# Loading the residual input one chunk earlier in the last stage of an attention block with a quantised linear layer

## The chip, the cores and the metric

The program runs on one core of one Trainium2 chip. The metric is the device time of one execution in microseconds (us).

## The reference

A transformer layer over x of 4 x 2048 tokens by 512, all in float32:

```python
x = x + attn(layernorm(x))        # 16 heads of 32, scores with a band of +0.1 near the diagonal, out @ Wo.T + bo
x = x + ffn(layernorm(x))         # one 512 x 512 linear layer
# ffn: both operands are quantised in blocks of 32 along the row:
scales = max(abs(block)) / 7.5    # q = nearest value of a 6-bit grid to block / scale
out = (xq * xs) @ (wq * ws).T + bias
```

## The kernel before

The 8192 tokens are cut into 16 chunks of 512 (`NCH`), a chunk into four tiles of 128 (`TT`). The kernel has two parts. `project` normalises x, makes q, k and v, and stores x + bo as `xb_d`. `attend_and_finish` computes attention for 64 units (`NU`), and then finishes the chunks one after the other; the change is in this last stage, from about 3800 us on.

Each engine has a written-out order of its own there, and semaphores tie them. For chunk c it does the following.

- SyncE (`block.sync`, the queue SP) issues three kinds of loads: `load_o(c)` (L614, 1 MB of attention output from `o_d`), `load_rec(c)` (L619, four loads of 256 KB in which each row of the reciprocal softmax sums is repeated over 32 partitions, from `rec_d`), and `load_xb(c)` (L629, 1 MB of x + bo). An instruction of this queue that waits holds back all behind it.
- GpSimd (POOL) waits for both, multiplies output by reciprocals in four operations (L1138), and, after ScalarE has made the high parts (`o_highs`, L904 to L908), makes the low parts in four more (L1142). Then it issues the store of chunk c - 3, a DMA that adds to what `out_y` holds (L1129).
- TensorE multiplies high and low parts by Wo (`out_part`, L795), into the banks of `ps_r`. VectorE adds x + bo (`residual`, L1012) and takes the moments (`norm_factors`).
- ScalarE takes the root (`normalise`, L897) and writes the normalised tile (L901); VectorE quantises it (L984 to L997). TensorE turns it (`turn_x`, L825) and multiplies it by the linear layer's weights (`linear`, L842).
- VectorE adds the sum (`last_sum`, L1028), in between the steps of quantising the next chunk. The last of the four is the end of chunk c, and counts `res_ready` up to 4(c + 1).

The orders of the loops are these (iteration c):

```python
# TensorE, L860:  out_project(c + 1, (0, 1)); turn_x(c); out_project(c + 1, (2, 3)); linear(c)
# ScalarE, L932:  high(c); o_highs(c + 2); normalise(c + 1)
# VectorE:        residual(c + 1, ..); low(c); norm_factors(c + 1); quantise(c + 1) with last_sum(c, ..) between
# SyncE, L697:    load_o(c + 2); load_rec(c + 2); load_xb(c + 2) if 1 <= c < 14
```

`x1` has three buffers, so `load_xb(c)` waits until chunk c - 3 has ended (`at_least(sp, res_ready, TT * (c - 2))`, L630). The waits in `load_o(c)` and `load_rec(c)` are for the low parts and the products of chunk c - 2.

Of the kernel before, what the change touches and what calls it, by code (L numbers as in the profile page):

```python
# [20 lines left out]
NCH = B * S // CH  # L21
# [20 lines left out]
def at_least(eng, sem, value):  # L42

    if isinstance(value, int) and value <= 0:
        return
    eng.wait_ge(sem, value)
# [378 lines left out]
def attend_and_finish(nc, sem, ident, band_f, q_hi_d, q_lo_d, k_hi_d, k_lo_d, v_d, xb_d, wo_hi_d, wo_lo_d, wd_hi_d,  # L425
# [108 lines left out]
    with ctx:  # L534
# [40 lines left out]
        def _(sp):  # L575
# [24 lines left out]
            def store_sum(unit):  # L600
                sp.wait_ge(sum_copied, unit + 1)
                sp.dma_start(sum_d[unit], sum_st[::HD, :]).then_inc(sum_out, 16)

            def load_den(g):
                sp.wait_ge(sum_out, 16 * QC * (g + 1))
                sp.dma_start(den[:], keys_of(sum_d, g)).then_inc(den_loaded, 16)

            def store_rec(g):
                sp.wait_ge(den_inverted, g + 1)
                sp.dma_start(keys_of(rec_d, g), rec[:]).then_inc(rec_out, 16)  # L610
# [3 lines left out]
            def load_o(c):  # L614
                at_least(sp, o_split, NHG * (1 if c == 1 else c - 1))
                sp.wait_ge(o_out, 16 * ((NHG - 1) * NCH + c + 1))
                sp.dma_start(o_raw(c)[:], o_by_chunk[c]).then_inc(o_in[c % 2], 16)

            def load_rec(c, gs=range(NHG)):  # L619
                at_least(sp, o_scaled, NHG * (1 if c == 1 else c - 1))  # L620
                if c == 2:
                    for n in range(CHAINS):
                        sp.wait_ge(merged[n], 16 * MERGES[n] * NU)
                sp.wait_ge(rec_out, 16 * (NG - QC + c // QC + 1))
                for g in gs:
                    sp.dma_start(o_rec(c)[:, g, :],
                                 rec_d[g * NCH + c].unsqueeze(1).to_broadcast([HG, HD, CH])).then_inc(rec_in[c % 2], 16)

            def load_xb(c):  # L629
                at_least(sp, res_ready, TT * (c - 2))  # L630
                sp.dma_start(x1[c % 3], xb_d[c]).then_inc(xb_in[c % 3], 16)
# [65 lines left out]
            for c in range(NCH):  # L697
                if c + 2 < NCH:
                    load_o(c + 2)
                    load_rec(c + 2)  # L700
                if 1 <= c < NCH - 2:
                    load_xb(c + 2)
                if c == 1:
                    store_sum(NU - 1)
                    load_den(NG - 1)
                if c == 3:
                    store_rec(NG - 1)
# [466 lines left out]
```

## Time and profile before

| | |
|---|---|
| median of 3 runs | 4214.98 us (4212.55 to 4217.68) |
| the profiled execution | 4214.98 us, of which the span from first to last instruction is 4213.2 us |
| TensorE busy | 4050.1 us (96%) |
| VectorE busy | 3354.1 us (80%) |
| GpSimd busy | 3022.6 us (72%) |
| ScalarE busy | 2408.7 us (57%) |
| granted TensorE clock, mean | 0.983 of full speed |

The busy shares are averages over stages with different limits. A transfer does not count as busy time of the engine that issues it; its landing is seen where another engine stops waiting.

### The profile page before, as it was taken

How to read it: one execution, taken by the hardware profiler on the slowest of the kernel's cores; microseconds unless marked ns; L12 is line 12 of the kernel's file. 1: busy time of each engine (PE TensorE's matmuls, PEld its weight loads, DVE VectorE, ACT ScalarE, POOL GpSimd, SP SyncE). 2: the span in 40 equal slices, each digit the busy share in tenths (PEclk: the TensorE clock that was granted, in tenths of full speed). 3: DMA queues.
4: the chain of work that ended last, by engine and by line, in shares of the span. 5: the costliest groups of instructions: out<-in, count | busy, mean ns of one | idle time of the engine just before them, and what ended most of it. 6: DMA issues, size and time to landing. Idle time of an engine off the chain costs nothing.

```text
span 4213.2 us, 60010 instructions
## 1 busy us (share of the span) xinstructions
PE 4050.1 (96%) x21328; PEld 2544.6 (60%) x21328; DVE 3354.1 (80%) x5630; ACT 2408.7 (57%) x4651; POOL 3022.6 (72%) x1118
## 2 busy tenths in 40 slices
PE   7999979999999999999999999999999999977998
PEld 6888855555555555555555555555555555536787
DVE  5444429888988888888888888888888888856887
ACT  2222213667676766666676666767676767652232
POOL 2111114889899888889898988888888888973552
PEclk9999987999999999999999999999999999998999
DMA  7878765999999999999999999999999999976665
GB/s 259 244 239 238 236 181 107 191 206 187 209 185 215 192 190 199 191 204 190 208 186 206 184 212 188 200 199 192 203 193 207 185 212 186 209 163 183 165 184 106
DMA packets 292263, 825.06 MB, mean 196 GB/s; under 512 B 28832, under 2 KB 95392, under 8 KB 229536
## 3 DMA queue, kind: packets, MB, share of 16 engines
q0 software_dynamic: 72960, 486.57, 58.7%
q1 hardware_dynamic: 219040, 335.09, 28.5%
q8 instruction: 152, 2.49, 0.2%
q14 instruction: 111, 0.91, 0.1%
HBM read 211.82 MB, written 156.24 MB: 87 GB/s over the span
## 4 chain that ended last, share of the span: by engine, by line
PE 65%; DVE 12%; ACT 3%; DMA 3%; POOL 1%; issue 1%; SPq 0%; POOLq 0%; ACTq 0%; DVEq 0%
PE ps_a L766 20%; PE ps_a L752 20%; PE ps_b L733 17%; DVE part_max L946 8%; PE ps_b L795 4%; ACT p_sb L922 3%; PE ps_b L842 3%; DVE p_sb L973 2%; PE ps_b L775 1%; POOL pair L1116 1%; DMA o_first<-o_d 1%; DMA q_st<-shift 1%; PE ps_a L825 1%; DMA pair<-pair 1%; DMA pair<-rec_d 0%
## 5 line engine op out<-in xcount | busy, mean ns | idle before, releaser
L946 DVE TENSOR_REDUCE part_max<-ps_b 128x1 f32<-128x512 f32 x4096 | 2512.3, 678 | 383.6 <-PE ps_b L733 383.3
L1116 POOL TENSOR_TENSOR pair<-p_sb 128x2048 f32<-128x2048 f32 x512 | 2456.0, 4817 | 121.0 <-ACT p_sb L922 117.2
L922 ACT ACTIVATE p_sb<-ps_a 128x512 f32<-128x512 f32 x4096 | 2085.3, 614 | 771.3 <-PE ps_a L752 767.1
L752 PE MATMUL ps_a<-q_st,k_st 97*128 97x512 f32 x4096 | 1686.1, 413 | 24.1 <-ACT p_sb L922 18.5
L733 PE MATMUL ps_b<-k_st,q_st 96*128 96x512 f32 x4096 | 1643.8, 405 | 29.8 <-POOL k_st L1096 29.6
L752 PEld LDWEIGHTS ps_a<-q_st,k_st 97*128 97x128 f32 x4096 | 773.8, 189 | 664.2 <-issue 424.6
L766 PE MATMUL ps_a<-p_sb,v_sb 128*32 128x512 f32 x8192 | 987.3, 599 | 31.9 <-DVE p_sb L973 18.7
L733 PEld LDWEIGHTS ps_b<-k_st,q_st 96*128 96x128 f32 x4096 | 787.1, 192 | 201.0 <-DVE part_max L946 36.1
L766 PEld LDWEIGHTS ps_a<-p_sb,v_sb 128*32 128x32 f32 x8192 | 223.8, 109 | 512.6 <-ACT p_sb L922 322.8
L1121 POOL DMA_DIRECT2D pair<-pair x384 | 332.5, 866 | 220.0 <-POOL pair L1116 170.2
L174 POOL TENSOR_TENSOR xb<-xin,bo_row 128x2048 f32<-128x2048 f32 x16 | 74.8, 4677 | 430.1 <-DMA xin<-in_x 419.7
L313 DVE SCALAR_TENSOR_TENSOR s_lo<-ps_p,bias,s_hi 128x512 fp32r<-128x512 f32 x128 | 95.9, 750 | 176.8 <-ACT s_hi L358 176.8
L358 ACT ACTIVATE s_hi<-ps_p,bias 128x512 fp32r<-128x512 f32 x128 | 88.2, 689 | 249.6 <-PE ps_p L409 199.0
L973 DVE TENSOR_TENSOR p_sb<-p_sb,band_f 128x520 f32<-128x520 f32 (+2 forms) x352 | 219.9, 652 | 5.7 <-ACT p_sb L922 5.7
L409 PE MATMUL ps_p<-x_hi,w_hi 128*128 128x512 f32 x512 | 204.1, 399 | 8.3 <-DVE x_lo L298 8.2
L409 PE MATMUL ps_p<-x_hi,w_lo 128*128 128x512 f32 x512 | 201.2, 393 | 0.0
L409 PE MATMUL ps_p<-x_lo,w_hi 128*128 128x512 f32 x512 | 199.6, 390 | 0.0
L795 PE MATMUL ps_b<-k_st 128*128 128x512 f32 x384 | 139.8, 405 | 19.6 <-DVE pair L1028 19.6
L842 PE MATMUL ps_b<-k_st 128*128 128x512 f32 x512 | 157.7, 389 | 0.2 <-DVE q_st L1004 0.2
L323 DVE TENSOR_TENSOR v_st<-ps_p,bv_row 128x512 f32<-128x512 f32 x64 | 44.2, 692 | 119.4 <-PE ps_p L409 119.4
L795 PE MATMUL ps_b<-k_st,q_st 128*128 128x512 f32 x384 | 134.6, 398 | 0.4 <-DVE p_sb L1012 0.4
L893 ACT ACTIVATE k_st<-ps_a 128x512 fp32r<-128x512 f32 x64 | 33.4, 604 | 160.7 <-PE ps_a L825 160.7
(97 smaller groups left out, 2404.6 us busy)
## 6 DMA issues: line engine op xcount, KB each, us to landing
pair<-pair POOLq DMA_DIRECT2D x448, 1024.0 KB, 8.7
q_st<-q_hi_d SPq DMA_DIRECT2D x128, 256.0 KB, 7.2
k_st<-k_hi_d SPq DMA_DIRECT2D x128, 256.0 KB, 11.6
xin<-in_x SPq DMA_DIRECT2D x16, 1024.0 KB, 8.4
xb_d<-xb SPq DMA_DIRECT2D x16, 1024.0 KB, 5.1
q_hi_d<-s_hi SPq DMA_DIRECT2D x64, 256.0 KB, 6.5
q_lo_d<-s_lo SPq DMA_DIRECT2D x64, 256.0 KB, 7.3
k_hi_d<-s_hi SPq DMA_DIRECT2D x64, 256.0 KB, 2.7
```

Of the source, the lines that this page charges most:

```text
L313: nc.vector.scalar_tensor_tensor(out=s_lo[:, n % RING], in0=ps_p[:, n % RING], scalar=bias[:, n // NHG, n % NHG:n % NHG + 1], in1=f32(s_hi ...
L409: last = nc.tensor.matmul(ps_p[:, n % RING], lhs, rhs, start=(k == 0 and j == 0), stop=(k == KB - 1 and j == 2))
L733: nc.tensor.matmul(ps_m[:, bank, :], q_st[0:ROWS, unit % RING_Q, h, t * P:(t + 1) * P], k_st[0:ROWS, g % 2, n, h, :], start=True, stop=Tru ...
L752: nc.tensor.matmul(ps_s[:, (HG * s + h) % RING_S, :], k_st[0:ROWS + 1, unit // QC % 2, kt // TT, h, kt % TT * P:(kt % TT + 1) * P], q_st[0 ...
L766: last = nc.tensor.matmul(ps_a[h * HD:(h + 1) * HD, RING_S, :], v_sb[:, kt, h * HD:(h + 1) * HD], p_sb[:, s % SLOTS, h, :], start=(kt == 0 ...
L795: last = nc.tensor.matmul(ps_r[:, t, :], lhs, rhs, start=(k == 0 and j == 0), stop=(k == NHG - 1 and j == 2))
L842: last = nc.tensor.matmul(ps_r[:, t, :], lhs, rhs, start=(k == 0 and j == 0), stop=(k == KB - 1 and j == 2))
L922: nc.scalar.activation(p_sb[:, s % SLOTS, h, :], ps_s[:, (HG * s + h) % RING_S, :], ACT.Exp, scale=SCALE).then_inc(p_ready, 1)
L946: nc.vector.tensor_reduce(part_max[:, unit % 2, col, n:n + 1], ps_m[:, max_place(unit, j) % RING_M, :], AX.X, ALU.max).then_inc(max_taken, 1)
L973: nc.vector.tensor_tensor(view, view, factor, ALU.mult).then_inc(banded, 1)
L1116: nc.gpsimd.tensor_tensor(pair[:, m % PAIR_RING], p_sb[:, s % SLOTS], p_sb[:, (s + 1) % SLOTS], ALU.add).then_inc(paired, 1)
L1121: pool.dma_start(pair[:, m % PAIR_RING], pair[:, (m - CHAINS) % PAIR_RING], accum_op=ALU.add).then_inc(merged[n % CHAINS], 16)
```

## The change

The load of x + bo stands one iteration earlier in SyncE's loop: chunk 3 in iteration 0, chunk 15 in iteration 12. The wait inside `load_xb` is unchanged.

```diff
                 if c + 2 < NCH:
                     load_o(c + 2)
                     load_rec(c + 2)
-                if 1 <= c < NCH - 2:
-                    load_xb(c + 2)
+                if c + 3 < NCH:
+                    load_xb(c + 3)
                 if c == 1:
                     store_sum(NU - 1)
                     load_den(NG - 1)
```

## Rows read from the trace of the kernel before

**Rows 1.** The page, chain that ended last, shares by engine.

```profile
PE 65%; DVE 12%; ACT 3%; DMA 3%; POOL 1%; issue 1%; SPq 0%; POOLq 0%; ACTq 0%; DVEq 0%
```

**Rows 2.** The chain in order of time, last stage: start us, us, what.

```profile
4114.91 5.45 PE ps_b L795 x24
...
4127.57 10.88 PE ps_b L842 x48
4138.45 5.44 PE ps_b L795 x24
...
4167.42 1.75 PE ps_a L825 x16
```

**Rows 3.** Waits of the SP queue from 3840 us: total us, times, longest.

```profile
SPq L631 <- DVE pair L1028: 217.4, 13, 22.0
```

**Rows 4.** SP's timeline, last stage: start us, us, engine, line, operation.

```profile
3819.34 0.91 SPq L617 DMA_DIRECT2D o_first<-o_d  x1
...
3851.31 0.35 SPq L631 DMA_DIRECT2D p_sb<-xb_d  x1
...
3856.65 0.38 SPq L617 DMA_DIRECT2D p_sb<-o_d  x1
...
4096.16 0.33 SPq L631 DMA_DIRECT2D p_sb<-xb_d  x1
4096.60 0.38 SPq L617 DMA_DIRECT2D p_sb<-o_d  x1
...
4118.47 0.33 SPq L631 DMA_DIRECT2D p_sb<-xb_d  x1
4118.91 0.38 SPq L617 DMA_DIRECT2D o_first<-o_d  x1
```

**Rows 5.** GpSimd's timeline; in brackets the idle time before and its releaser.

```profile
3832.66 4.93 POOL L1138 TENSOR_TENSOR p_sb<-p_sb,pair 128x512 f32<-128x512 f32 x4 [22.86 <-DMA pair<-rec_d]
...
3881.12 5.04 POOL L1138 TENSOR_TENSOR p_sb<-p_sb,pair 128x512 f32<-128x512 f32 x4 [20.23 <-DMA pair<-rec_d]
...
4105.41 1.23 POOL L1129 DMA_DIRECT2D out_y<-pair  x1
4120.04 5.04 POOL L1138 TENSOR_TENSOR p_sb<-p_sb,pair 128x512 f32<-128x512 f32 x4 [13.39 <-DMA pair<-rec_d]
```

**Rows 6.** ScalarE's timeline.

```profile
3838.16 0.28 ACT L897 ACTIVATE std<-mom,eps 128x4 f32<-128x4 f32 x1
...
4106.44 0.30 ACT L897 ACTIVATE std<-mom,eps 128x4 f32<-128x4 f32 x1 [5.00 <-DVE mom L102]
...
4125.11 0.64 ACT L908 ACTIVATE k_st<-p_sb 128x512 fp32r<-128x512 f32 x1 [0.63 <-POOL p_sb L1138]
4131.04 0.30 ACT L897 ACTIVATE std<-mom,eps 128x4 f32<-128x4 f32 x1 [5.29 <-DVE mom L102]
```

**Rows 7.** VectorE's timeline, the last sums of chunks 0 and 11.

```profile
3850.60 0.68 DVE L1028 TENSOR_TENSOR pair<-ps_b,p_sb 128x512 f32<-128x512 f32 x1
...
4117.76 0.68 DVE L1028 TENSOR_TENSOR pair<-ps_b,p_sb 128x512 f32<-128x512 f32 x1
```

**Rows 8.** DMA queues in 4096:4107 (first row), 4107:4120 (two), 4126:4130, 4100:4104: packets, MB, share of 16 engines.

```profile
q1 hardware_dynamic: 851, 2.46, 61.6%
...
q0 software_dynamic: 528, 1.05, 49.7%
q1 hardware_dynamic: 354, 0.73, 16.2%
...
q1 hardware_dynamic: 203, 0.41, 26.2%
...
DMA packets 575, 1.21 MB, mean 302 GB/s; under 512 B 31, under 2 KB 31, under 8 KB 561
```

**Rows 9.** All issues of L617 (`load_o`), time from issue to landing.

```profile
DMA to landing us min/median/max: 5.6/8.2/36.0
```

**Rows 10.** Window: its length, each engine's busy us (count), granted clock, DMA share, GB/s.

```profile
3830.00:3860.00 30.00, 16.82 (x71) 13.91 (x72) 19.27 (x26) 10.25 (x18) 22.57 (x17) 0.72 0.30 109
```

## The prediction

> **What bounds the kernel now.** I read the page first, for the chain that ended last: 65% of it is TensorE [rows 1]. The change touches only SyncE's loop in the last stage, so I followed the chain in order of time there. It is an unbroken line of TensorE work: `out_project(13, ..)` starts at 4114.91, the same step for chunk 14 at 4138.45 [rows 2]. So an undisturbed chunk takes 23.5 us, and TensorE sets it. Then I asked the waits of the SP queue, since that is what is reordered. There is one large one: `load_xb` waits for the last sum, 13 times, 217.4 us in all [rows 3]. Last I laid the timelines of SP, GpSimd, ScalarE and VectorE side by side from 4096 to 4143 us, to see what stands behind that wait and who needs it when [rows 4 to 7].
>
> Call E(c) the end of chunk c, that is, its fourth last sum. `load_xb(c + 3)` needs E(c). The trace has E(11) at about 4118.44 (4117.76 + 0.68, [rows 7]) and `load_xb(14)` at 4118.47 [rows 4]. The load of x + bo thus goes out at the first moment its buffer is free. Right behind it, at 4118.91, goes `load_o(15)` [rows 4], whose own waits were over long before.
>
> **What the change does to the queue.** Before, the order is O3 R3 X3 O4 R4 X4 ...; after, it is X3 O3 R3 X4 O4 R4 ... (O, R and X for the loads of output, reciprocals and x + bo). X(c + 3) has the same wait as before, E(c), and was already issued on the spot. It gains nothing. But O(c + 3) and its four R loads now stand behind the wait for E(c), where before they stood behind the one for E(c - 1). They are issued one whole chunk later, for chunks 3 to 15, 13 times. The first goes from 3819.34 to just after 3851.31, where X3 goes out now [rows 4].
>
> The other things moved past a wait are cheap. The store of the last sums and the load of its denominators (iteration 1) wait for E(1), not E(0). Their reciprocal is taken on VectorE behind iteration 2, a chunk later, and is first needed for R12. They stand ahead of O4, though: X3 went out at 3851.31 and O4 at 3856.65, 5.34 us later, while the usual gap is 0.44 us (4096.16 to 4096.60) [rows 4]. That puts 4.9 us on the path, once.
>
> **Who needs the late loads.** ScalarE's order is `high(c)`, `o_highs(c + 2)`, `normalise(c + 1)`. `o_highs(c + 2)` waits for GpSimd's products, which wait for O and R of chunk c + 2. If they are late, the root for chunk c + 1 is late, although its moments are there, and with it the quantising of c + 1 on VectorE, in which the last sums of chunk c sit. So E(c) comes to hang on loads that are issued at E(c - 1): a loop of one chunk's length. Its terms:
>
> 1. From the end E(c - 1) to the issue of O(c + 2): 0.44 us [rows 4].
> 2. From there to GpSimd's start. Before, for chunk 14, it is 4096.60 to 4120.04, 23.4 us [rows 4, 5]. Of this a part is a collision with the add-store, issued at 4105.41 [rows 5]. Up to 4107 the loads' queue moved 851 packets, and 354 after it, while the store's queue moved 528 [rows 8]. With the store not there (4126:4130) the loads' tail moved 203 packets in 4 us, 50.8 per us [rows 8]. 354 at this rate are 7.0 us, not 13. The landing would be at about 4114, and GpSimd would start under 1 us later: 18.2 us from the issue, an estimate. In the new order the add-store goes out 5 us behind the products and the next loads some 13 us behind them, so the store is nearly done by then, and I take 18.2. The bounds are 17 and 24.5, the latter for chunk 4 (3856.65 to 3881.12, [rows 4, 5]).
> 3. From GpSimd's start through four products and the last high part to the root. The trace has this late case once, for chunk 2: 3832.66 to 3838.16, 5.5 us [rows 5, 6]. It is between 5.5 and 9.6 if VectorE's two-input operations stretch the products; VectorE is idle then, so 5.5.
> 4. From the root to E: 4106.44 to 4118.44 is 12.0 us; in the late case 3838.16 to 3851.28 is 13.1 [rows 6, 7]. I take 12.3.
>
> The sum is 0.44 + 18.2 + 5.5 + 12.3 = 36.4 us per chunk in place of 23.5. The rest of a chunk's work is hidden: TensorE needs 23.5 of 36.4 us, and the moments are ready some 11 us behind E(c - 1), the root waits till 24. TensorE will stand idle some 13 us per chunk, and its granted clock falls after such gaps (0.72 in 3830:3860 with 16.8 us busy of 30, [rows 10]); that slack covers it, as long as no more than half the work runs at half clock.
>
> E(0), which no late load touches, stays at 3851.3. Then E(13) = 3851.3 + 13 x 36.4 + 4.9 = 4329.4. Chunk 15 is the last with loads; from here the end runs as before, 4213.2 - 4167.4 = 45.8 us from `turn_x(14)` [rows 2], which starts at E(13) now, since its input is ready just before. The span is 4375; with the 1.8 us around it (4214.98 - 4213.2) the time is **4377 us**, +3.8%. The profiled execution is itself the median of the runs shown. A difference under 0.2% (8 us) can't be told from none in this kernel.
>
> **One rule weighed.** The tail of the R loads moves at 26.2% of 16 engines, 4.2 engines [rows 8]; it is slow for that. The Trainium skill ("DMA: Bandwidth & Descriptors", section "Anatomy of one DMA") puts a DMA at about 2 us plus its bytes at 436 GB/s; for the 3 MB that is 9.2 us, and the sum by it would be 4255. The same page ("Why a DMA increments its semaphore by 16 and not by 1") says that a DMA uses as many engines as divide the outermost dimension of both sides; that is 4 here (four heads), and with that rule the trace agrees.
>
> **Rivals.**
>
> - *The add-store still collides with the R loads.* Then term 2 is 23.4, a chunk is 41.6, and the time 3851.3 + 13 x 41.6 + 4.9 + 45.8 + 1.8 = 4445. For it: it does so now. Against: the spacing above. Chance 0.12.
> - *The three loads land at the speed of X and O.* The 302 GB/s of 4100:4104 [rows 8] gives 10.4 us for 3.15 MB, with 1 us on each side 11.9 from the issue of O; a chunk takes 30.1 and the time is 4295. For it: R loads may be slow now only since they queue behind older ones. Against: 26.2%. Chance 0.06.
> - *Only TensorE's own need counts.* The loop is then two chunks long: 0.44 + 18.2 + 5.0 + 1.3 to the first low part, and 29.7 from `out_project` to E, that is 54.6, or 27.3 per chunk, and about 4256. ScalarE's order speaks against it. Chance 0.03.
> - *Not slower.* The lead is enough after all. The root for chunk 13 was taken at 4131.04, with the last high part of chunk 14 done at 4125.75, 5.3 us ahead [rows 6]. In the new order, O and R would have to be there 4131.04 - 4118.47 - 0.44 - 5.5 = 6.6 us from the issue. O alone takes 8.2 at the median, 5.6 at best [rows 9]. At up to 6.6 us the time stays at 4215, and the most that an earlier X could give back is 1 us or so. Chance 0.04, of which 0.01 is a gain by something I don't see.
>
> **Numbers.** The forecast has 0.75: 4377. Terms 2 to 4 at their low ends (17, 5.5, 12.0) give 35.0 and 4358; at 19.5 and 13.1 they give 38.5 and 4404. The colliding case reaches 4445, so the range is 4350 to 4450. It leaves out the three fast cases and little more. Slower has 0.96, same 0.03, faster 0.01.
>
> **What the profile would show.** SP's timeline: X, O, R in one burst behind each last sum, about 36 us apart from 3851 on. GpSimd: its products start some 18 us behind O, with idle time put down to the `rec_d` load in both kinds of chunk. ScalarE: the root right behind the last `o_highs`, idle before it on GpSimd's products, as at 3838.16. TensorE: idle over 10 us per chunk, a lower clock from 3850 to 4330. Everything before 3850 us is as it was. It would be wrong if the spacing of the issues is above 40 (collision), near 30 (R loads not slow by themselves), or if the root is not what waits.

## The result and the profile after

The changed kernel takes 4373.16 us at the median of four runs (4372.11 to 4378.46), against 4214.42 us (4212.55 to 4217.68): 1.0379 times the time, with a 95% interval of 1.0361 to 1.0396. The profiled execution has a span of 4373.3 us. The forecast was 4377 us. One later execution of the kernel before, among the twelve beside four of the experiments, took 8089.64 us and is left out of every ratio.

The page first: the busy line, and the chain that ended last by engine, which answers to [rows 1].

```profile
PE 4084.8 (93%) x21328; PEld 2568.6 (59%) x21328; DVE 3331.9 (76%) x5630; ACT 2411.5 (55%) x4651; POOL 3002.9 (69%) x1118
...
PE 56%; DVE 14%; DMA 7%; ACT 3%; issue 2%; POOL 2%; SPq 1%; POOLq 0%; ACTq 0%
```

TensorE's part of the chain fell from 65% to 56%, that of the transfers rose from 3% to 7%. The SP queue's timeline, last stage, answers to [rows 4].

```profile
3847.87 0.34 SPq L631 DMA_DIRECT2D p_sb<-xb_d  x1
3848.31 1.94 SPq L617 DMA_DIRECT2D o_first<-o_d  x1
...
3884.00 0.33 SPq L631 DMA_DIRECT2D p_sb<-xb_d  x1
...
3889.12 0.38 SPq L617 DMA_DIRECT2D p_sb<-o_d  x1
...
3922.68 0.33 SPq L631 DMA_DIRECT2D p_sb<-xb_d  x1
...
4215.80 0.33 SPq L631 DMA_DIRECT2D p_sb<-xb_d  x1
4216.24 0.38 SPq L617 DMA_DIRECT2D o_first<-o_d  x1
...
4252.60 0.33 SPq L631 DMA_DIRECT2D p_sb<-xb_d  x1
...
4288.90 0.33 SPq L631 DMA_DIRECT2D p_sb<-xb_d  x1
```

`load_xb` still goes out the moment a chunk ends, and `load_o` right behind it. From the end of chunk 0 (3847.87) to that of chunk 12 (4288.90) it is 441.0 us, 36.75 per chunk. Before, an undisturbed chunk took TensorE's 23.5 us [rows 2], and the mean of the same twelve was 24.3 us (3851.31 to 4143.07), since chunks 2, 4 and 6 took 28 to 29 us. One such chunk in the timelines of GpSimd, ScalarE (two rows) and VectorE (three), for [rows 5 to 7]:

```profile
4235.09 4.92 POOL L1138 TENSOR_TENSOR o_first<-o_first,k_st 128x512 f32<-128x512 f32 x4 [25.79 <-DMA k_st<-rec_d]
...
4240.05 0.63 ACT L908 ACTIVATE q_st<-o_first 128x512 fp32r<-128x512 f32 x1 [0.59 <-POOL o_first L1138]
4240.58 0.28 ACT L897 ACTIVATE std<-mom,eps 128x4 f32<-128x4 f32 x1
...
4226.20 0.16 DVE L102 SCALAR_TENSOR_TENSOR mom<-mom 128x4 f32<-128x4 f32 x1
4240.90 0.18 DVE L1019 RECIPROCAL rstd<-std 128x4 f32<-128x4 f32 x1 [14.53 <-ACT std L897]
...
4251.89 0.68 DVE L1028 TENSOR_TENSOR pair<-ps_b,p_sb 128x512 f32<-128x512 f32 x1
```

The moments of the next chunk are there at 4226.4. The root is taken at 4240.58, directly behind the last high part, and VectorE stood idle 14.5 us for it. The waits from 3840 us on say the same in sums (total us, times, longest), and the window of one chunk and that of the whole stage show what is left of TensorE (columns as in [rows 10]):

```profile
DVE rstd L1019 <- ACT std L897: 189.3, 14, 16.1
POOL o_first L1138 <- DMA k_st<-rec_d: 179.7, 7, 27.0
...
POOL p_sb L1138 <- DMA pair<-rec_d: 155.5, 6, 27.6
...
4218.00:4254.40 36.40, 25.77 (x107) 20.81 (x106) 18.55 (x32) 7.05 (x12) 11.03 (x9) 0.81 0.42 112
3850.00:4330.00 480.00, 341.75 (x1470) 278.83 (x1469) 251.54 (x422) 101.29 (x172) 144.56 (x118) 0.83 0.43 115
```

TensorE idles 10.6 us of 36.4, at a granted clock of 0.81. In the kernel before, the wait for the root is not among the larger waits at all.

### The profile page after: what moved, and what is told of

Same layout as the page of the kernel before. It is cut to its first block, busy times and chain, and to the rows that moved or that the text cites. A ratio compares the mean times of both kernels' runs of the same rounds, so it can differ in the third digit from the quotient of the medians.

```text
span 4373.3 us, 60010 instructions
## 1 busy us (share of the span) xinstructions
PE 4084.8 (93%) x21328; PEld 2568.6 (59%) x21328; DVE 3331.9 (76%) x5630; ACT 2411.5 (55%) x4651; POOL 3002.9 (69%) x1118
## 3 DMA queue, kind: packets, MB, share of 16 engines
q1 hardware_dynamic: 219040, 335.09, 27.3%
## 4 chain that ended last, share of the span: by engine, by line
PE 56%; DVE 14%; DMA 7%; ACT 3%; issue 2%; POOL 2%; SPq 1%; POOLq 0%; ACTq 0%
PE ps_a L766 19%; PE ps_a L752 19%; PE ps_b L733 17%; DVE part_max L946 9%; ACT p_sb L922 2%; DVE p_sb L973 2%; DMA k_st<-rec_d 2%; DMA pair<-rec_d 2%; PE ps_b L775 1%; SPq L626 1%; DVE pair L1028 1%; DMA o_first<-o_d 1%; POOL p_sb L1138 1%; POOL o_first L1138 1%; DVE peak L984 1%
## 5 line engine op out<-in xcount | busy, mean ns | idle before, releaser
L752 PE MATMUL ps_a<-q_st,k_st 97*128 97x512 f32 x4096 | 1686.5, 413 | 20.1 <-ACT p_sb L922 16.7
L766 PE MATMUL ps_a<-p_sb,v_sb 128*32 128x512 f32 x8192 | 989.6, 600 | 32.7 <-DVE p_sb L973 21.0
L795 PE MATMUL ps_b<-k_st 128*128 128x512 f32 x384 | 154.4, 446 | 77.4 <-DVE pair L1028 77.4
L795 PE MATMUL ps_b<-k_st,q_st 128*128 128x512 f32 x384 | 152.4, 447 | 73.9 <-DVE pair L1028 73.9
L1138 POOL TENSOR_TENSOR o_first<-o_first,k_st 128x512 f32<-128x512 f32 x28 | 34.5, 1255 | 179.7 <-DMA k_st<-rec_d 179.7
L842 PE MATMUL ps_b<-k_st 128*128 128x512 f32 x512 | 157.7, 389 | 0.0
```

The lines of the kernel that those rows point to most:

```text
L752: nc.tensor.matmul(ps_s[:, (HG * s + h) % RING_S, :], k_st[0:ROWS + 1, unit // QC % 2, kt // TT, h, kt % TT * P:(kt % TT + 1) * P], q_st[0 ...
L766: last = nc.tensor.matmul(ps_a[h * HD:(h + 1) * HD, RING_S, :], v_sb[:, kt, h * HD:(h + 1) * HD], p_sb[:, s % SLOTS, h, :], start=(kt == 0 ...
L795: last = nc.tensor.matmul(ps_r[:, t, :], lhs, rhs, start=(k == 0 and j == 0), stop=(k == NHG - 1 and j == 2))
L842: last = nc.tensor.matmul(ps_r[:, t, :], lhs, rhs, start=(k == 0 and j == 0), stop=(k == KB - 1 and j == 2))
L1138: nc.gpsimd.tensor_tensor(o_raw(c)[:, g, :], o_raw(c)[:, g, :], o_rec(c)[:, g, :], ALU.mult).then_inc(o_scaled, 1)
```

## The experiments

Two edits recur. **Root first** turns ScalarE's order round. **Reciprocals on 16** cuts the four reciprocal loads of a chunk by head and not by group of heads; bytes, row length and number stay.

```diff
-                if c + 2 < NCH:
-                    o_highs(c + 2)
                 if c + 1 < NCH:
                     normalise(c + 1)
+                if c + 2 < NCH:
+                    o_highs(c + 2)
```

```diff
-                for g in gs:
-                    sp.dma_start(o_rec(c)[:, g, :],
-                                 rec_d[g * NCH + c].unsqueeze(1).to_broadcast([HG, HD, CH])).then_inc(rec_in[c % 2], 16)
+                for h in gs:
+                    sp.dma_start(o_rec(c)[h * HD:(h + 1) * HD],
+                                 rec_by_chunk[c, h].unsqueeze(0).to_broadcast([HD, NHG, CH])).then_inc(rec_in[c % 2], 16)
```

**Changed kernel, root first.**

> The changed kernel, with ScalarE's order in the last stage turned round: the root and normalised tile of chunk c + 1 ahead of the high parts of chunk c + 2. Theory (ScalarE's order closes a loop of one chunk, 36.8 us as measured): the loop is then two chunks long, from the end of c over 0.44 + 18.5 us of loads, 5 of products, 1.3 to the first low part, and 29.7 on TensorE and VectorE to the end of c + 2, so 27.5 us per chunk, or up to 30.5 where the add-store collides with the loads; time 4255 to 4295. Rival (late loads cost by themselves, whoever waits for them, for example by TensorE's lower clock or by the DMA queues): the chunks stay at 36 to 37 us, time 4365 to 4380.

4311.4 us, ratio 1.0226 (1.0197 to 1.0254). The waits for the root are gone, and a chunk takes less than 36.75: two chunk ends in the SP queue, with the add-store and the products of chunk 8 on GpSimd between them.

```profile
3993.54 0.33 SPq L631 DMA_DIRECT2D p_sb<-xb_d  x1
3993.98 0.38 SPq L617 DMA_DIRECT2D p_sb<-o_d  x1
...
4058.96 0.33 SPq L631 DMA_DIRECT2D p_sb<-xb_d  x1
...
3995.24 1.28 POOL L1129 DMA_DIRECT2D out_y<-pair  x1
4018.34 6.97 POOL L1138 TENSOR_TENSOR p_sb<-p_sb,pair 128x512 f32<-128x512 f32 x4 [21.83 <-DMA pair<-rec_d]
```

65.4 us for two chunks, 32.7 each. The direction is the theory's, the price is not: the time is above the 4295 us expected at most. The add-store now goes out 1.3 us behind the output load, and the loads take 24.4 us instead of 18.4; the products take 7.0 us beside a busy VectorE. The run does not isolate ScalarE's order, though, as the same edit on the kernel before shows below.

**Changed kernel, reciprocals on 16.**

> The changed kernel, with the four reciprocal loads of a chunk cut by head (32 partitions each, outermost 32 on both sides) in place of by group of heads (outermost 4); same bytes, same row length of 2 KB, same number of loads. Theory (the loads are late since they run on 4 of 16 engines): they run on all, the three loads land some 11 us behind the issue of the output load and not 18.5, a chunk takes 0.44 + 11 + 5.5 + 12 = 29 us, time about 4273 (4255 to 4290). Rival (rows of 2 KB or repeated reads of one source row are slow by themselves): no change, 4373. The queue's share in the tail, 26% before, decides as well.

4287.75 us, ratio 1.0173 (1.0149 to 1.0197). Two chunk ends and the start of the products between them, then the loads' queue near the end of its burst: in 4054:4060 of this run, and in 4226:4230 of the changed kernel without the edit.

```profile
4047.11 0.35 SPq L632 DMA_DIRECT2D p_sb<-xb_d  x1
...
4078.27 0.35 SPq L632 DMA_DIRECT2D p_sb<-xb_d  x1
...
4060.65 5.03 POOL L1139 TENSOR_TENSOR p_sb<-p_sb,pair 128x512 f32<-128x512 f32 x4 [20.05 <-DMA pair<-rec_d]
...
q1 hardware_dynamic: 643, 1.16, 90.1%
...
q1 hardware_dynamic: 203, 0.40, 26.2%
```

The output load goes out 0.45 us after the chunk's end, so the loads take 13.1 us (4047.56 to 4060.65), and a chunk 31.2 us. At the end of the burst the queue is at 90.1% of the engines and not 26.2%. It moves 107 packets per us, some of them still the output's, and not 51: twice as many and not four times. A packet now holds its engine about 0.13 us and not 0.08 (an estimate from share, window and packets), and no run shows why. The loads got 5.3 us shorter and the chunk 5.6 us: in the changed kernel the landing of these loads is on the path about one to one.

**Changed kernel, both edits.**

> The changed kernel with both edits. Theory: the loop of two chunks is 0.44 + 11.5 + 5.5 + 1.3 + 29 = 47.7 us, 23.9 per chunk, next to TensorE's 23.5, so the whole loss goes: 4210 to 4225. Rival (a part of the loss is in something else that the change did, the later x + bo or the moved store of the last sums): over 4240.

4269.33 us, ratio 1.0129 (1.0105 to 1.0153). That is over 4240, the rival's side. The chain in order of time shows what is on the path:

```profile
4032.38 14.08 DMA pair<-rec_d
4046.61 9.05 POOL p_sb L1139 x4
4055.66 1.24 POOL q_st L1143
4057.03 7.30 PE ps_b L796 x24
```

It is still the late loads, with the products stretched from 4.9 to 9.05 us. The theory expected the whole loss to go, and 1.29% of it is left. As the same edits on the kernel before show below, about half of that is the price of the root-first order itself (0.65%), and the other half is still the change's.

**Six chunks late.** The changed order for chunks 3 to 8 only.

```diff
-                if 1 <= c < NCH - 2:
+                if c < 6:
+                    load_xb(c + 3)
+                if 6 < c < NCH - 2:
                     load_xb(c + 2)
```

> The changed order for chunks 3 to 8 only; from then on the order of before. Theory (each chunk whose loads go out a chunk late costs the same): 6 of 13 chunks at 36.8 us and the rest at 23.5, so 6 x 13.2 + 2 - 3.4 = 78 us over before, time about 4292. Rival (the loss sits in the start of the stage, with the denominators' load, or builds up): near 4373 or near 4240.

4284.26 us, ratio 1.0164 (1.0139 to 1.0188): 70 us over its own runs of before (4214.53), 11.6 us per late chunk, against 159 / 13 = 12.2 for the whole change. The time expected was about 4292. The ends of chunks in the SP queue, around the switch:

```profile
4031.56 0.33 SPq L631 DMA_DIRECT2D p_sb<-xb_d  x1
...
4069.14 0.35 SPq L631 DMA_DIRECT2D p_sb<-xb_d  x1
...
4091.02 0.35 SPq L631 DMA_DIRECT2D p_sb<-xb_d  x1
...
4116.41 0.35 SPq L631 DMA_DIRECT2D p_sb<-xb_d  x1
```

37.6 us for the last late one, then 21.9 and 25.4. The loss comes per chunk and ends at once with its cause.

**The kernel before, root first.**

> The kernel before, with ScalarE's order turned round (root of c + 1 ahead of the high parts of c + 2). Theory: in the steady part the root had 5.3 us to spare, so nothing there; only at the start, where chunk 2 was late, TensorE's 14.7 us of idling ahead of out_project(2) shrink by the 4.4 us between the first low part (3838.8) and the last sum it waited for (3843.2). 4208 to 4213, a fifth of a per cent at most. Rival (the order costs in every chunk, before as well): under 4195.

4263.25 us, ratio 1.0103 (1.0086 to 1.012). The expectation was wrong, in sign too. The low parts of two neighbouring chunks on GpSimd:

```profile
4062.75 7.09 POOL L1142 TENSOR_TENSOR q_st<-p_sb,k_st 128x512 fp32r<-128x512 f32 x4 [14.21 <-ACT k_st L908]
...
4087.37 9.20 POOL L1142 TENSOR_TENSOR k_st<-o_first,q_st 128x512 fp32r<-128x512 f32 x4 [10.45 <-ACT q_st L908]
```

Now the high parts are late. GpSimd waits 14.2 us for them, makes the low parts beside VectorE's quantising (7 to 9 us and not 5), and TensorE waits for the low parts. The order that makes the root wait keeps the high parts early; in the kernel before it is the right one.

**The kernel before, reciprocals on 16.**

> The kernel before, with the reciprocal loads on all engines. Theory: the loads have a chunk's lead and TensorE sets the pace, so in the steady part nothing; at the start the reciprocals of chunk 2 land some 10 us sooner and the 14.7 us idling shrinks to 5 or less: 4203 to 4208. Rival (the loads' landing times matter in every chunk): under 4190.

4186.18 us, ratio 0.9925 (0.9911 to 0.9939); a second time 4187.7 us, 0.9924 (0.9911 to 0.9936). Chunks run at 23.5 us on the mean from chunk 1 on. More came back than was expected, since two starts were too slow, not one. From the last issue of GpSimd's L1102, near the end of attention (at 3808.9 before and 3791.1 here), to the end the kernel took 404.3 us and takes 391.5. The other 17.8 us lie ahead of it. Part of them is scatter: over the profiles this issue falls between 3800.6 and 3810.9 with the loads cut by group, and between 3787.9 and 3796.6 with the loads cut by head. The gain itself shows in the last unit of attention, where before the products of chunk 1 waited for their load behind reciprocals:

```profile
3724.08 7.11 SPq L626 DMA_DIRECT2D k_st<-rec_d  x1
3731.80 4.30 SPq L617 DMA_DIRECT2D o_first<-o_d  x1
...
DVE o_first L1034 <- DMA o_first<-o_d: 36.1, 1, 36.1
```

(The SP queue and the waits of the kernel before.) With the edit these issues take 1.25 and 0.38 us, and this wait is no longer among the largest.

**The kernel before, both edits.**

> The kernel before, with both edits. Theory: TensorE's idling at the start of the stage goes, 10 to 15 us: 4198 to 4205; the steady part stays at 23.5 us a chunk. Rival (products of chunk c + 2 now fall on VectorE's two-input operations, 9 us and not 5, and hold up the quantising): no gain or a loss against 4214.

4247.5 us, ratio 1.0065 (1.0046 to 1.0084): the rival. With these runs the change can be priced under each setting, as a difference of two ratios:

| | before | changed | the change costs |
|---|---|---|---|
| as it is | 1 | 1.0379 | 3.8%, 160 us |
| root first | 1.0103 | 1.0226 | 1.2%, 52 us |
| reciprocals on 16 | 0.9925 | 1.0173 | 2.5%, 105 us |
| both | 1.0065 | 1.0129 | 0.6%, 27 us |

Each of the last three costs is uncertain by some 12 to 14 us (an estimate from the intervals). They are no clean shares of the 160 us, since root first makes the kernel before itself 1.0% slower, and a slower chunk leaves late loads more room. In the changed kernel alone, root first gives back 64 us (1.0379 to 1.0226), and reciprocals on 16 give back 87 us (1.0379 to 1.0173). So both the order on ScalarE and the slow loads carry a large part, and with both away about a sixth is left.

**The opposite of the change.** x + bo of chunk c + 1 in iteration c.

```diff
-                if 1 <= c < NCH - 2:
-                    load_xb(c + 2)
+                if 2 <= c < NCH - 1:
+                    load_xb(c + 1)
```

> The opposite of the change: on the kernel before, x + bo of chunk c + 1 in iteration c, for c from 2 to 14, so one iteration later. The output and reciprocal loads then stand behind no wait for a last sum of the chunk before. Theory (only the place of the wait for the last sum against the output and reciprocal loads matters, and these have enough lead before already): no change within 8 us, 4207 to 4222, with the output loads issued some 13 us earlier in the trace. Rival (an earlier x + bo is worth something by itself, so a later one costs): 3 us or more per chunk, over 4250.

4203.42 us, ratio 0.997 (0.9957 to 0.9983); a little under the band. x + bo is late now, VectorE waits for it, and the kernel is no slower for it. These are VectorE's waits before the residual, in total us and times:

```profile
DMA p_sb<-xb_d: 24.7, 11
PE ps_b L795: 14.3, 15
```

Chunks from 1 on take 23.5 us on the mean. Before, chunks 2, 4 and 6 took 28 to 29 us; there VectorE's small operations on the moments fell on GpSimd's products and several of them took 1.1 to 1.3 us and not 0.15. From the last issue of L1102 to the end it is 404.3 - 395.1 = 9.2 us less. The profiles differ by another 8 us ahead of the stage, where nothing in the code differs; that part stays unexplained.

**Both gains together.** Reciprocals on 16 and x + bo later, beside reciprocals on 16 alone (4187.7, above; its expectation: 

> The kernel before with the reciprocal loads on all engines, a second time, beside the next one on the same chip. 4182 to 4190, as the first time.

).

> The same with x + bo one iteration later (chunk c + 1 in iteration c). Theory: with the reciprocals on all engines the chunks run at TensorE's 23.5 us from chunk 1 on, so nothing is left that an earlier output load could give: 4180 to 4190, no difference to its neighbour. Rival (the wait for the last sum ahead of the output loads costs a little in every chunk, even in the kernel before, which is why the shift alone gained 0.3%): 8 us or more under its neighbour.

4229.91 us, ratio 1.0037 (1.0023 to 1.0051), 42 us over its neighbour: both theory and rival fell. GpSimd's products and VectorE at the same time:

```profile
3918.31 5.48 POOL L1139 TENSOR_TENSOR o_first<-o_first,k_st 128x512 f32<-128x512 f32 x4
...
3918.06 5.75 DVE L95 TENSOR_TENSOR mom<-stats 128x4 f32<-128x4 f32 x1
3923.74 0.15 DVE L96 TENSOR_TENSOR mom<-stats 128x4 f32<-128x4 f32 x1
```

The loads have landed before the low parts of the chunk ahead are done, so GpSimd starts its four products without a pause, at 3918.3, just where VectorE begins its moments. An operation on 4 columns, 0.15 us as a rule, takes 5.75: as long as all four products. The chain that ended last runs through it in full, here and in most chunks of this stage (`3918.06 5.75 DVE mom L95`), and most chunks take 27.5 us. The Trainium skill ("SBUF — State Buffer", section "SBUF: two separate sides") says that VectorE and GpSimd share one pair of ports as an exclusive lock, which a VectorE operation with two SBUF inputs needs against a GpSimd operation that reads SBUF; L95 is such an operation, and the trace agrees that one of the two waited. Why it waited for four products here, and in the kernel before for about one (1.1 to 1.3 us), no run shows. Loads can be too early as well as too late.

## Why the prediction was right

- *x + bo gains nothing, the loads behind it go out a chunk late.* The rows of the SP queue show it. That x + bo's own lead is worth nothing was shown by moving it the other way.
- *ScalarE's order closes a loop of one chunk.* The root stands behind the last high part in each chunk, VectorE waits for it 189.3 us in 14 times, and turning the order gives back 64 of the 160 us, though the turned order has a price of its own. Loads that land 5.3 us sooner make the chunk 5.6 us shorter. That the loss is per chunk was shown by the six late chunks.
- *The terms.* 0.44 forecast and 0.44 measured. 18.2 for the loads; measured 18.85 in the chunk shown, and 18.4 on the mean of the 13 (16.0 to 20.1, from issue to products). 5.5 and 5.49. 12.3 and 11.99 (4240.58 to 4252.57). Sum 36.4, measured 36.75 on the mean of the twelve chunks, or 36.6 without the one that has the load of the denominators.
- *No collision with the add-store.* It is all but over when the next loads start at 4253: in 4244:4253 its queue moved 507 packets, in 4253:4258 only 21.
- *TensorE is covered.* It idles 10.6 us per chunk and not some 13, since at a granted clock of 0.81 its work took 25.8 us and not 23.5. That costs the chunk nothing: from root to end it is 11.99 us, as before.
- *Slow since on four engines.* Shown by cutting the same bytes otherwise: 18.4 to 13.1 us. The Trainium skill's rule of the outermost dimension ("DMA: Bandwidth & Descriptors", section "Why a DMA increments its semaphore by 16 and not by 1") held: 26.2% of the engines with 4 outermost, 90.1% with 32. The other rule weighed, 2 us and bytes at 436 GB/s (same page of the Trainium skill, section "Anatomy of one DMA — SWDGE (gpsimd) path"), is a fit for DMAs that GpSimd issues, and these are SyncE's. Its estimate was 9.2 us from the issue of x + bo; measured are 18.8 us on the mean, and 13.5 with reciprocals on 16 (4047.11 to 4060.65).

Three terms were off, each by a few us.

- *The 4.9 us for the store and load of the sums.* O4 went out 5.1 us behind X4 (3884.00 to 3889.12), but x + bo had then landed, and the loads took 16.0 us, so this chunk (38.7 us) was some 2 us longer than its neighbours.
- *"E(0), which no late load touches, stays at 3851.3."* It came at 3847.87, 3.4 us earlier. 0.6 us are there already at the last issue of L1102 (3808.94 before, 3808.33 now). 1.7 us lie between it and chunk 2's products, at 3830.36 and not at 3832.66 [rows 5], now that the loads of chunk 3 are not queued behind its reciprocals. 1.1 us are VectorE's quantising, which no longer falls on chunk 3's products (12.0 us from root to end and not 13.1, [rows 6, 7]).
- *The end runs as before.* It took 48.2 us from E(13) (row below) and not 45.8. `turn_x(14)` started 1.1 us behind E(13), at 4326.16, and from there to the end it is 47.1 us. That is not the change's doing, as far as the runs show: the kernel before with reciprocals on 16, and the one with x + bo later, take 47.0 us there. The granted clock over the last 24 to 26 us was 0.87 in the profile of before, and 0.77 or 0.78 in the other three.

```profile
4324.41 0.68 DVE L1028 TENSOR_TENSOR pair<-ps_b,p_sb 128x512 f32<-128x512 f32 x1
```

From E(0) to E(13) (4325.09) it is 477.2 us, where 478.1 were forecast. The three differences, -3.4, -0.9 and +2.4 us, add up to the span's: 4373.3 and not 4375.2. That they nearly cancel is luck; that the thirteen chunks come out within 1 us is mostly the loop's terms, and in part the 4.9 us too many against chunks that were a little longer than 36.4.

The rival of TensorE's own need was priced too low: 27.3 us per chunk (its terms give 4259, not 4256), measured 32.7 where the loop of one chunk was open. That has in it the add-store's collision with the loads, and the root-first order's own cost. And "in place of 23.5" takes the undisturbed chunk; the kernel before ran at 24.3 on the mean. The forecast did not use this number.

## What to carry to other kernels

In a queue that executes in order, moving an instruction forward moves its wait forward too: ask first what stands behind the wait, and whether the moved instruction was late at all. Then look in the order of each engine behind the late data for work that needs none of it, as the root here; it shortens the loop through the late data from two chunks to one. A load with spare lead can still be shortened with gain where the lead is short, at the start of a stage, and what it then triggers must be placed as carefully as what was late.

## What was not expected of the hardware

A VectorE operation on 128x4 values took 5.75 us beside four GpSimd products of 5.48 us in all, 1.1 to 1.3 us beside such products in the kernel before, and 0.15 us alone. The same 1 MB of reciprocals in four loads of 256 KB lands 5.3 us sooner when cut by head (32 partitions) than by group, yet at twice the packets per us and not at four times; while the loads cut by group are backed up, SP's issue of a load of 1 MB took 4.30 us and not 0.38. After gaps of 10 us TensorE's granted clock in a chunk was 0.81 of full speed, a mixture of its levels of 1.2 and 2.4 GHz.
